# A shuffle moved one step later and cut in two, two weight loads moved ahead of their layer, and fewer filler matmuls

## The chip, the cores and the metric

The kernel runs on 1 core of one Trainium2 chip. Its time is the device time of that core in microseconds (us). Engines are named as the profile names them: PE is TensorE (the matmuls), PEld its weight loads, DVE is VectorE, ACT is ScalarE, POOL is GpSimd, SP is SyncE, which here only issues DMAs.

## The reference, cut to what matters

Four layers follow one another on x of shape (8, 256, 512), each added to its input after a layer norm:

```python
x = x + _L0_xattn_ref(_layernorm(x), ctx, ctx, encoding, Wq, bq, Wk, bk, Wv, bv, Wm, bm)
x = x + _L0_ffn_ref(_layernorm(x), ...)      # 64 experts, the top 6 of each row
x = x + _L1_xattn_ref(_layernorm(x), ctx, Wq, bq, Wk, bk, Wv, bv, Wo, bo)
x = x + _L1_ffn_ref(_layernorm(x), w1, w3, w2, wr)
```

The two attention layers have 16 heads of 16 channels over 512 positions. Only the first one turns its queries and keys by a rotary encoding, in which neighbouring channels change places:

```python
q = t * freqs[0] + rotate_half(t) * freqs[1]          # first attention layer alone
scores = einsum('bdhn,bdhm->bhnm', q, k) / sqrt(HD)
prob = softmax(scores); x = einsum('bhnm,bdhm->bdhn', prob, v)
out = einsum('oi,bin->bon', Wm, x) + bm
```

The last layer computes, for each of the 2048 rows, gates over 8 routes from wr and a hidden row from w1, w3 and w2, and sums the gated rows by route:

```python
route_probs = softmax(xr @ wr.T); routes_k, indices_k = top_k(route_probs, 2)
gates = routes_k / sum(routes_k)
h = silu(silu(xr @ w1.T) @ w3.T) @ w2.T
for k in range(2): out = out.at[indices_k[:, k]].add(gates[:, k:k+1] * h)
```

## The kernel before, in words

The program is four stages, each a block of its own whose engines all start together: `attention` with the tag a0, `mixture` (m0), `attention` with the tag a1, and `routed_sum` (m1). X stays in on-chip memory throughout.

**Attention.** The main loop has 8 batches of 16 steps. A batch has four quarters ("quads") of four heads, and each quarter four steps, numbered `at` 0 to 3. With s the step in its batch, at is s mod 4. The order of each engine's work is written out by hand in its own `step` function; engines meet only through semaphores.

In one step PE does, twice over (once for each pair of heads): two matmuls of shifted scores (`a0st`, L628), two of plain scores (`a0sc`, L607) for the step 8 ahead, and one piece of other work: either the product with the values (`weigh`, L642) or half a "unit" (`unit_half`, L552). The plain scores go through a ring of three banks; the matmul of one bank waits until the maximum of what stood there three uses before has been taken (`ring_free`). In the first step of a quarter PE also turns the row maxima of a finished quarter (`turn_max`, L614), which takes a place in the same ring.

DVE takes the maxima of the plain scores (`maximum`, L855), four in each step, over 512 columns each. In the first batch of a0 it has one small instruction of the layer norm's moments behind each maximum (`moments`); at s = 2 of every later batch it inverts the sums of the batch before (L954).

A unit is one projection of 128 channels. UNITS gives two of them to each quarter: k1 and q1 of the next batch in quarter 0, v0 and v1 in quarter 1, k0 and q0 of the batch after next in quarter 2, o0 and o1 of the batch before in quarter 3. The first unit of a quarter leaves PSUM in step at = 1 and the second in step at = 3, by ACT (`project_out`, L748, writes `qf`). For a unit of q or k in a0, DVE then shuffles its channels (`shuffle_unit`, L847, `shuf` from `qf`), and POOL multiplies, adds and cuts the result in two parts (`rotate_and_cut`, L1022 to L1042, seven instructions), which SP stacks by six DMAs (`load_stacks`, L401) where the scores read them. POOL starts on k1, q1, k0 and q0 at s = 2, 6, 10 and 12; SP loads the stacks at s = 6, 10, 14 and at s = 0 of the next batch. Each engine does its instructions in order, so SP's row maxima (`store_row_max`, L437), which the shifted scores of the next quarter wait for, stand behind the stacks. In a1 there is no shuffle: `rotary` is false.

Ahead of the loop nine units and the scores of the first 8 steps are made; their shuffles are `shuffle_unit` calls that stay.

**The end of an attention stage.** The last output product needs the last quarter's values, which DVE divides and SP and ACT place by DMA (`place_last`, L408). PE does the half of the product that needs them last (c = 1), and ahead of it twelve filler matmuls of 512 columns that compute nothing that is used (`keep_warm`, L653).

**The last layer.** m1 goes through 16 tiles of 128 rows: PE turns a normalised tile (L1681), multiplies it by wr (`m1small`, L1706) and by w1 (`m1first`, L1713), later by w3 (`m1second`, L1690). PE waits for wr and w1 ahead of its first tile (`weights_in[0]`), and for w3 and w2 ahead of the first product with w3. SP issues the four loads (L1663) as the stage's first work. At the stage's start DVE normalises tile 0 (L1798), and does the moments of the last tiles (`rest_at_once`, L226 to L213) before its first maximum (L1806).

Of the kernel before, what the change touches and what calls it, by code (L numbers as in the profile page):

```python
# [236 lines left out]
def attention(nc, tag, dram, X, mem, scale, rows, collected, norm, following, start_on_pool=None):  # L237
# [7 lines left out]
    with ExitStack() as ctx:  # L245
# [173 lines left out]
        def _(sp):  # L419
# [94 lines left out]
            def body(b):  # L514
                for s in range(STEPS):
# [7 lines left out]
                    if (b, s) == (1, 0) and "gate_w" in dram:  # L523

                        sp.dma_start(mem["gate_w"][:], dram["gate_w"]).then_inc(mem["gate_in"], 16)
# [20 lines left out]
        def _(pe):  # L546
# [279 lines left out]
        def _(dve):  # L826
# [21 lines left out]

            def maximum(gs, j):
                q, nt = gs // MT, gs % MT  # L850
                if nt == 0 and j == 0 and q >= 2:
                    dve.wait_ge(t_made, q - 1)
                dve.wait_ge(sc_made, QUAD * gs + j + 1)
                col = 8 * (j % 2) + 4 * (j // 2) + nt
                dve.tensor_reduce(mx[q % 2][:, col:col + 1], sc[:, sc_use[gs, j] % BANKS, :], AX.X, ALU.max,  # L855
                                  negate=True).then_inc(max_set, 1)
# [76 lines left out]
            def unit_out(unit, bank=misc):  # L933
# [3 lines left out]
                if name in QK:  # L937
                    shuffle_unit(name, b)
                elif name[0] == "o":
# [34 lines left out]
            def step(g):  # L974
# [125 lines left out]
def mixture(nc, d, X, mem, norm):  # L1100
# [6 lines left out]
    with ExitStack() as ctx:  # L1107
# [129 lines left out]
        def _(pe):  # L1237
# [56 lines left out]
            for t in range(AHEAD):  # L1294
                turn(t)
                if t == 0:
                    pe.wait_ge(mem["gate_in"], 16)
                    logits_of(0)
# [299 lines left out]
def routed_sum(nc, d, X, mem, norm, out):  # L1598
# [6 lines left out]
    with ExitStack() as ctx:  # L1605
# [9 lines left out]
        w1, w3, w2 = (sb(n, [128, KT, N], F32) for n in ("w1", "w3", "w2"))  # L1615
        wr = sb("wr", [128, KT, R_N], F32)
# [18 lines left out]
        weights_in = [sem(f"weights_in{n}") for n in range(2)]  # L1635
# [25 lines left out]
        def _(sp):  # L1661
            for n, t, name in ((0, wr, "wr"), (0, w1, "w1"), (1, w3, "w3"), (1, w2, "w2")):
                sp.dma_start(t[:], d[name]).then_inc(weights_in[n], 16)  # L1663
# [10 lines left out]
        def _(pe):  # L1674
# [24 lines left out]
            def tile(kt, t):  # L1699
# [18 lines left out]
                if kt == 1:  # L1718

                    pe.wait_ge(weights_in[1], 32)  # L1720
# [7 lines left out]
            pe.wait_ge(weights_in[0], 32)  # L1728
# [114 lines left out]
def program(nc, d, out):  # L1843

    with ExitStack() as ctx:
# [9 lines left out]
        for name in ("passed", "moments_chain", "made", "gate_in"):  # L1855
# [9 lines left out]
        attention(nc, "a1", layers[1], X, mem, 0.25, Collected(nc, ctx, X, mem), True, norms["a1"], norms["m1"])  # L1865
# [60 lines left out]
```

## Time and profile before

| what | value |
|---|---|
| time before, median of 3 runs | 1720.25 us (1717.31 to 1724.14) |
| the profiled execution's own time | 1720.74 us |
| its span, first to last instruction | 1719.0 us |
| mean granted TensorE clock | 0.983 |
| busy in the span: PE, DVE, ACT, POOL | 96%, 62%, 49%, 43% |
| stage a0 (s = 0 of its loop to its last L628) | 55.98 to 509.84 us |
| stage a1 (the same) | 1079.08 to 1530.58 us |
| stage m1 (first DVE instruction to the end) | 1548.56 to 1719 us |

A busy share is an average over stages with different limits. PE is busy nearly all of the time, so a change is worth what it takes from the time in which PE works or stands still; idle time of another engine costs nothing unless PE waits for it. Times in rows are from the span's start.

### The profile page before, as it was taken

Reading aid. Unit: us, or ns where it says so; the run is one execution under the profiler, and the core shown is the slowest. Engines: PE = TensorE matmul, PEld = TensorE weight load, DVE = VectorE, ACT = ScalarE, POOL = GpSimd, SP = SyncE. Lnnn points to the kernel's source line nnn. Section 1 sums busy time; section 2 is a strip of 40 time slices with the busy share of each in tenths; the row PEclk is TensorE's granted clock in tenths of the full one; section 3 lists DMA queues with packets and bytes.
Section 4 is the critical chain, followed back from the end, with each engine's and each line's share of the span. In section 5 each row is a group of like instructions: output and inputs, shape, how many; then the busy total and the mean of one; then the engine's idle time right before and its main releaser. Section 6 shows DMA issues by size and latency. Waiting matters only on the chain. (4 is left out here: it accounts for less than half of the span.)

```text
span 1719.0 us, 30476 instructions
## 1 busy us (share of the span) xinstructions
PE 1652.4 (96%) x10568; PEld 790.0 (46%) x10568; DVE 1072.2 (62%) x2232; ACT 847.0 (49%) x1653; POOL 746.9 (43%) x669
## 2 busy tenths in 40 slices
PE   9899999999998999999999978899999999998998
PEld 5333333333334554788877843233332333336764
DVE  5987888788875773222222258687788787863221
ACT  1377777777673331222222210577766777653443
POOL 5847665756102776211111147867766643000000
PEclk9899999999999999999999988899999999999999
DMA  7544555355317301899999767889678835204000
GB/s 201 81 90 102 113 114 108 86 112 103 60 32 258 98 26 27 273 352 350 349 348 346 254 212 132 147 157 164 144 161 160 162 85 101 64 13 160 0 0 12
DMA packets 121229, 247.51 MB, mean 144 GB/s; under 512 B 24466, under 2 KB 25874, under 8 KB 120724
## 3 DMA queue, kind: packets, MB, share of 16 engines
q1 hardware_dynamic: 90804, 186.21, 40.6%
q0 software_dynamic: 20480, 42.04, 11.9%
q10 hardware_dynamic: 9824, 17.70, 2.9%
q8 instruction: 70, 1.15, 0.3%
q14 instruction: 51, 0.42, 0.1%
HBM read 153.05 MB, written 40.47 MB: 113 GB/s over the span
## 5 line engine op out<-in xcount | busy, mean ns | idle before, releaser
L855 DVE TENSOR_REDUCE a1mx<-a1sc 128x1 f32<-128x512 f32 x512 | 331.5, 683 | 87.1 <-PE a1sc L607 86.7
L855 DVE TENSOR_REDUCE a0mx<-a0sc 128x1 f32<-128x512 f32 x512 | 328.1, 684 | 76.0 <-PE a0sc L607 75.7
L794 ACT ACTIVATE a0probs<-a0st 128x512 f32<-128x512 f32 x512 | 277.7, 595 | 145.5 <-PE a0st L628 143.7
L794 ACT ACTIVATE a1probs<-a1st 128x512 f32<-128x512 f32 x512 | 277.7, 594 | 140.2 <-PE a1st L628 137.4
L1339 PEld LDWEIGHTS m0up<-m0gxT,m0w 128*128 128x128 f32 x1536 | 181.4, 192 | 31.6 <-issue 31.6
L1339 PE MATMUL m0up<-m0gxT,m0w 128*128 128x128 f32 x1536 | 182.0, 275 | 1.6 <-ACT m0gxT L1404 1.6
L1584 POOL DMA_INDIRECT m0gx<-token_rows,m0tokens x64 | 61.0, 954 | 238.3 <-PE m0tp L1318 227.7
L642 PE MATMUL a0o_ps<-a0probs,a0vz 128*32 128x512 f32 x1024 | 137.2, 608 | 0.2 <-ACT a0probs L794 0.2
L642 PE MATMUL a1o_ps<-a1probs,a1vz 128*32 128x512 f32 x1024 | 136.6, 605 | 0.2 <-ACT a1probs L794 0.2
L628 PE MATMUL a1st<-a1qst,a1kst 49*128 49x512 f32 x512 | 130.2, 502 | 4.9 <-DMA a1qst<-a1mrow 4.8
L138 POOL DMA_INDIRECT X<-expert_rows,index x72 | 112.9, 1568 | 49.7 <-DMA X<-expert_rows,index 34.1
L628 PE MATMUL a0st<-a0qst,a0kst 49*128 49x512 f32 x512 | 129.9, 500 | 4.6 <-DMA a0qst<-a0mrow 4.6
L1411 ACT ACTIVATE m0sg<-m0up 128x128 f32<-128x128 f32 x64 | 17.8, 278 | 235.2 <-PE m0up L1339 235.2
L628 PEld LDWEIGHTS a1st<-a1qst,a1kst 49*128 49x128 f32 x512 | 48.6, 184 | 179.8 <-ACT a1probs L794 138.6
L628 PEld LDWEIGHTS a0st<-a0qst,a0kst 49*128 49x128 f32 x512 | 48.5, 184 | 179.4 <-ACT a0probs L794 139.5
L607 PE MATMUL a1sc<-a1kst,a1qst 48*128 48x512 f32 x512 | 121.9, 425 | 6.1 <-DVE a1mx L855 4.1
L607 PE MATMUL a0sc<-a0kst,a0qst 48*128 48x512 f32 x512 | 122.8, 420 | 4.4 <-DVE a0mx L855 2.0
L1539 DVE TENSOR_TENSOR m0hx<-m0up,m0sg 128x128 f32<-128x128 f32 x64 | 18.7, 292 | 155.2 <-ACT m0sg L1412 155.2
L1574 POOL DMA_INDIRECT table<-m0choices,index x96 | 95.9, 999 | 44.6 <-issue 27.3
L1531 DVE TENSOR_SCALAR m0eo<-m0down,m0tokens 128x512 f32<-128x512 f32 x64 | 48.0, 750 | 73.7 <-PE m0down L1328 70.9
L1022 POOL TENSOR_TENSOR a0shuf<-a0shuf,a0sin_t 128x512 f32<-128x512 f32 x30 | 38.5, 1283 | 110.1 <-DVE a0shuf L847 110.1
L607 PEld LDWEIGHTS a1sc<-a1kst,a1qst 48*128 48x128 f32 x512 | 61.1, 188 | 30.2 <-DVE a1mx L855 13.7
(273 smaller groups left out, 2555.6 us busy)
## 6 DMA issues: line engine op xcount, KB each, us to landing
m0w<-in_gate_up SPq DMA_DIRECT2D x64, 768.0 KB, 6.2
m0w<-in_down SPq DMA_DIRECT2D x64, 256.0 KB, 6.8
expert_rows<-m0eo ACTq DMA_DIRECT2D x64, 256.0 KB, 7.3
a0kst<-a0halves SPq DMA_DIRECT2D x96, 128.0 KB, 4.5
a1kst<-a1halves SPq DMA_DIRECT2D x96, 128.0 KB
a0qst<-a0halves SPq DMA_DIRECT2D x93, 128.0 KB, 4.4
a1qst<-a1halves SPq DMA_DIRECT2D x93, 128.0 KB, 5.2
m0w<-in_down SPq DMA_DIRECT2D x64, 128.0 KB, 8.5
```

The lines of the kernel that those rows point to most:

```text
L138: pool.indirect_dma_start(out=self.X[:, CT * b + t, :], out_offset=None, in_=self.mem["expert_rows"], in_offset=self.offset(CT * b + t, k) ...
L607: pe.matmul(sc[:, sc_use[gs, 2 * pair + e] % BANKS, :], qst[p][at:at + SCORE_K, i, 128 * nt:128 * (nt + 1)], kst[p][at:at + SCORE_K, i, :] ...
L628: pe.matmul(st[:, (n + e) % BANKS, :], kst[p][at:at + SHIFT_K, i, 128 * mt:128 * (mt + 1)], qst[p][at:at + SHIFT_K, i, :], start=True, sto ...
L642: mm = pe.matmul(o_ps[32 * j:32 * (j + 1), :], vz[b % 2][:, mt, QUAD * quad + j, :], probs[g % PROBS][:, j, :], start=(mt == 0), stop=(mt ...
L794: nc.scalar.activation(probs[g % PROBS][:, 2 * pair + e, :], st[:, n % BANKS, :], ACT.Exp, scale=scale).then_inc(exp_set, 1)
L855: dve.tensor_reduce(mx[q % 2][:, col:col + 1], sc[:, sc_use[gs, j] % BANKS, :], AX.X, ALU.max, negate=True).then_inc(max_set, 1)
L1022: pool.tensor_tensor(sh, sh, sin_t[:], ALU.mult).then_inc(pool_chain, 1)
L1339: mm = pe.matmul(wide[p][:, 128 * m:128 * (m + 1)], w1[r][:, k, 128 * m:128 * (m + 1)], gxT[p][:, k, :], start=(k == 0), stop=(k == KT - 1))
L1531: dve.tensor_scalar(eo[p][:], down[p][:], weight_of, None, ALU.mult).then_inc(eo_set, 1)
L1539: dve.tensor_tensor(hx[p][:, 0, :], wide[p][:, 128:256], sg[:, 0, :], ALU.mult)
L1574: pool.indirect_dma_start(out=table, out_offset=bass.IndirectOffsetOnAxis(index[:, t, k:k + 1].bitcast(U32), 0), in_=choices[:, t, k, :], ...
L1584: pool.indirect_dma_start(out=gx[e % GATHERED][:], out_offset=None, in_=token_rows, in_offset=bass.IndirectOffsetOnAxis(tokens[:, e, 0:1]. ...
```

## The change

Three parts. First, in a0 the shuffle of a q or k unit of the main loop no longer stands behind the step in which ACT writes the unit, but in the next step, as two shuffles of 256 columns, one behind the second and one behind the fourth maximum (`shuffle_half`). The mark that POOL waits for comes with the second half. Second, the loads of wr and w1 move from the start of m1 to the beginning of the last batch of a1; the two tensors are made ahead of a1 and live through it. Their semaphore is the one that the gate weights of m0 use, under a new name. Third, the fillers at the end of each attention stage go from twelve to nine.

```diff
@@ attention, SP, body(b)
+                    if (b, s) == (B - 1, 0) and collected:
+                        for name in ("wr", "w1"):
+                            sp.dma_start(mem[name][:], dram[name]).then_inc(mem["ahead_in"], 16)
@@ attention, PE, end of the stage
                 if c == 1:
-                    keep_warm(st[:, 1, :], 12, N)
+                    keep_warm(st[:, 1, :], 9, N)
@@ attention, DVE
+            def shuffle_half(unit, h):
+                if rotary and unit is not None and unit[0] in QK:
+                    m, some = number(*unit), slice(h * N // 2, (h + 1) * N // 2)
+                    if h == 0:
+                        dve.wait_ge(qf_set, m + 1)
+                        own(dve)
+                    shuffled = dve.stream_shuffle(shuf[m % 2][:, some], qf[m % 2][:, some], [n ^ 4 for n in range(32)])
+                    if h == 1:
+                        shuffled.then_inc(shuf_set, 1)
...
@@ attention, DVE, unit_out
-                if name in QK:
-                    shuffle_unit(name, b)
-                elif name[0] == "o":
+                if name[0] == "o":
@@ attention, DVE, step, behind maximum(gs, j) and next(moments, None)
+                    if j % 2 and at == 2:
+                        shuffle_half(unit_of(b, quad, 0), j // 2)
+                    if j % 2 and at == 0 and g > 0:
+                        shuffle_half(unit_of((g - 1) // STEPS, (quad - 1) % QUADS, 1), j // 2)
@@ routed_sum
-        w1, w3, w2 = (sb(n, [128, KT, N], F32) for n in ("w1", "w3", "w2"))
-        wr = sb("wr", [128, KT, R_N], F32)
+        w1, wr = mem["w1"], mem["wr"]
+        w3, w2 = (sb(n, [128, KT, N], F32) for n in ("w3", "w2"))
...
-            for n, t, name in ((0, wr, "wr"), (0, w1, "w1"), (1, w3, "w3"), (1, w2, "w2")):
-                sp.dma_start(t[:], d[name]).then_inc(weights_in[n], 16)
+            for t, name in ((w3, "w3"), (w2, "w2")):
+                sp.dma_start(t[:], d[name]).then_inc(weights_in, 16)
...
-            pe.wait_ge(weights_in[0], 32)
+            pe.wait_ge(mem["ahead_in"], 48)
```

DVE in batch 1 of a0, from its first k1 shuffle to its k0 shuffle; L855 are the maxima, L847 the shuffle, L954 the inverse at s = 2. Before:

```order
L847 STREAM_SHUFFLE a0shuf<-a0qf 128x512
L855 TENSOR_REDUCE a0mx<-a0sc 128x1 x4
L954 RECIPROCAL a0rden<-a0den 128x64
L855 TENSOR_REDUCE a0mx<-a0sc 128x1 x4
L847 STREAM_SHUFFLE a0shuf<-a0qf 128x512
L855 TENSOR_REDUCE a0mx<-a0sc 128x1 x24
L847 STREAM_SHUFFLE a0shuf<-a0qf 128x512
```

And now, where L870 are the maxima, L860 the half shuffles and L967 the inverse:

```order
L860 STREAM_SHUFFLE a0shuf<-a0qf 128x256
L870 TENSOR_REDUCE a0mx<-a0sc 128x1 x2
L860 STREAM_SHUFFLE a0shuf<-a0qf 128x256
L967 RECIPROCAL a0rden<-a0den 128x64
L870 TENSOR_REDUCE a0mx<-a0sc 128x1 x6
L860 STREAM_SHUFFLE a0shuf<-a0qf 128x256
L870 TENSOR_REDUCE a0mx<-a0sc 128x1 x2
L860 STREAM_SHUFFLE a0shuf<-a0qf 128x256
L870 TENSOR_REDUCE a0mx<-a0sc 128x1 x22
```

A whole shuffle ahead of four maxima has become two halves with a pair of maxima before each; the inverse at s = 2 now stands directly behind a half.

DVE in batch 0 of a0, steps 3 to 5, where the instructions between the maxima are the moments (L203 to L213, on 128x12). Before:

```order
L200 TENSOR_SCALAR a0err<-a0var 128x12
L847 STREAM_SHUFFLE a0shuf<-a0qf 128x512
L855 TENSOR_REDUCE a0mx<-a0sc 128x1
L203 TENSOR_SCALAR a0rstd<-a0err 128x12
L855 TENSOR_REDUCE a0mx<-a0sc 128x1
L207 TENSOR_TENSOR a0err<-a0rstd 128x12
L855 TENSOR_REDUCE a0mx<-a0sc 128x1
L210 SCALAR_TENSOR_TENSOR a0err<-a0err,a0var 128x12
L855 TENSOR_REDUCE a0mx<-a0sc 128x1
L213 SCALAR_TENSOR_TENSOR a0rstd<-a0err,a0rstd 128x12
```

And now:

```order
L200 TENSOR_SCALAR a0err<-a0var 128x12
L870 TENSOR_REDUCE a0mx<-a0sc 128x1
L203 TENSOR_SCALAR a0rstd<-a0err 128x12
L870 TENSOR_REDUCE a0mx<-a0sc 128x1
L207 TENSOR_TENSOR a0err<-a0rstd 128x12
L860 STREAM_SHUFFLE a0shuf<-a0qf 128x256
L870 TENSOR_REDUCE a0mx<-a0sc 128x1
L210 SCALAR_TENSOR_TENSOR a0err<-a0err,a0var 128x12
L870 TENSOR_REDUCE a0mx<-a0sc 128x1
L213 SCALAR_TENSOR_TENSOR a0rstd<-a0err,a0rstd 128x12
L860 STREAM_SHUFFLE a0shuf<-a0qf 128x256
```

The shuffle of q1 left the place ahead of step 4's first maximum; its second half is now behind step 4's last one.

SP around the start of the last batch of a1 (L447 and L449 store a quarter's values, L437 row maxima). Before:

```order
L437 DMA a1qst<-a1mrow 1x8x128 x2
L447 DMA a1den<-a1u 32x1x64
L449 DMA a1scr_u<-a1u 128x512
L447 DMA a1den<-a1u 32x1x64
L449 DMA a1scr_u<-a1u 128x512
L437 DMA a1qst<-a1mrow 1x8x128 x2
```

And now:

```order
L437 DMA a1qst<-a1mrow 1x8x128 x2
L447 DMA a1den<-a1u 32x1x64
L449 DMA a1scr_u<-a1u 128x512
L529 DMA wr<-in_wr 128x32
L529 DMA w<-in_w 128x2048
L447 DMA a1den<-a1u 32x1x64
L449 DMA a1scr_u<-a1u 128x512
L437 DMA a1qst<-a1mrow 1x8x128 x2
```

The two loads stand between the stores of step 13 of batch 6 and those of step 1 of batch 7.

## Rows read from the trace of the kernel before

**Rows 1.** Timeline around m1's start: start us, us, engine, line, operation, tiles, [idle before].

```profile
1549.26 0.66 PE L1681 MATMUL m1tp<-ident,m1xl 128*128 128x128 f32 x4 [1.88 <-DVE m1xl L1798]
...
1549.95 0.59 ACT L1756 COPY m1xT<-m1tp 128x512 f32<-128x512 f32 x1 [15.99 <-PE m1tp L1681]
...
1553.23 0.16 DVE L213 SCALAR_TENSOR_TENSOR m1rstd<-m1err,m1rstd 128x4 f32<-128x4 f32 x1
...
1554.34 1.88 PE L1706 MATMUL m1small<-m1wr,m1xT 128*128 128x8 f32 x8 [4.42 <-DMA m1w<-in_w]
...
1556.33 0.17 DVE L1806 TENSOR_REDUCE m1nmax<-m1small 128x1 f32<-128x8 f32 x1 [2.93 <-PE m1small L1706]
...
1556.90 1.28 ACT L1775 ACT_TABLE_LOAD   x1
```

**Rows 2.** Chain of waits, the first two tiles of m1: start us, us, what.

```profile
1556.21 5.58 PE m1first L1713 x32
...
1562.94 1.06 PE m1small L1706 x8
1563.99 3.67 PE m1first L1713 x32
```

**Rows 3.** Busy time by stretch, m1's start; the seventh column is the granted TensorE clock.

```profile
1553.00:1554.00 1.00, 0.00 (x0) 0.00 (x0) 0.33 (x3) 0.00 (x0) 0.00 (x0) 0.61 0.97 401
...
1560.00:1561.00 1.00, 1.00 (x11) 1.00 (x10) 0.00 (x0) 0.00 (x0) 0.00 (x0) 0.98 1.05 408
```

**Rows 4.** Instructions of the weights of m1: how long their three large loads took.

```profile
DMA to landing us min/median/max: 5.1/8.2/10.5
```

**Rows 5.** Busy time by stretch, a1's last batch; the last two columns are DMA share, GB/s.

```profile
1480.00:1485.00 5.00, 5.00 (x40) 1.47 (x37) 4.75 (x8) 3.27 (x7) 0.00 (x0) 1.00 0.01 3
```

**Rows 6.** Timeline, the fillers at the end of a1.

```profile
1534.96 10.57 PE L653 MATMUL a1st<-a1wk 128*128 128x512 f32 x24
```

**Rows 7.** Busy time by stretch beside these fillers, with DMA share and GB/s last.

```profile
1541.50:1545.00 3.50, 3.50 (x10) 1.52 (x8) 0.00 (x0) 0.00 (x0) 0.00 (x0) 1.00 0.00 0
```

**Rows 8.** Timeline of PE, steps 10 and 14 of a batch of a0 and of a1.

```profile
215.57 0.50 PE L628 MATMUL a0st<-a0qst,a0kst 49*128 49x512 f32 x2
...
229.85 0.50 PE L628 MATMUL a0st<-a0qst,a0kst 49*128 49x512 f32 x2
...
1291.14 0.50 PE L628 MATMUL a1st<-a1qst,a1kst 49*128 49x512 f32 x2
...
1305.03 0.50 PE L628 MATMUL a1st<-a1qst,a1kst 49*128 49x512 f32 x2
```

**Rows 9.** Timeline, step 10 of the same a0 batch, behind the k0 shuffle.

```profile
216.93 2.46 DVE L855 TENSOR_REDUCE a0mx<-a0sc 128x1 f32<-128x512 f32 x4
...
217.58 0.58 PE L607 MATMUL a0sc<-a0kst,a0qst 48*128 48x512 f32 x2
```

**Rows 10.** Timeline of DVE, the inverse at s = 2 of batch 3.

```profile
247.88 0.53 DVE L954 RECIPROCAL a0rden<-a0den 128x64 f32<-128x64 f32 x1
```

**Rows 11.** Timeline, steps 3 to 6 of batch 0 of a0.

```profile
78.93 0.71 DVE L847 STREAM_SHUFFLE a0shuf<-a0qf 128x512 f32<-128x512 f32 x1
...
79.90 0.80 PE L628 MATMUL a0st<-a0qst,a0kst 49*128 49x512 f32 x2 [4.19 <-DMA a0qst<-a0mrow]
...
87.50 1.27 POOL L1042 TENSOR_TENSOR a0halves<-a0qf,a0halves 128x512 f32<-128x512 f32 x1
...
87.98 0.82 DVE L207 TENSOR_TENSOR a0err<-a0rstd 128x12 f32<-128x12 f32 x1
...
90.69 0.15 DVE L207 TENSOR_TENSOR a0err<-a0rstd 128x12 f32<-128x12 f32 x1
```

**Rows 12.** Timeline, q0's stacks in batches 0 and 4, and the scores of batch 4's quarter 1.

```profile
70.17 3.77 SPq L401 DMA_DIRECT2D a0qst<-a0halves  x6
...
292.02 3.78 SPq L401 DMA_DIRECT2D a0qst<-a0halves  x6
...
307.72 0.50 PE L628 MATMUL a0st<-a0qst,a0kst 49*128 49x512 f32 x2
```

More of the change, by code:

```diff
@@ L523, in body @@
                     if (b, s) == (1, 0) and "gate_w" in dram:
-                        sp.dma_start(mem["gate_w"][:], dram["gate_w"]).then_inc(mem["gate_in"], 16)
+                        sp.dma_start(mem["gate_w"][:], dram["gate_w"]).then_inc(mem["ahead_in"], 16)
+                    if (b, s) == (B - 1, 0) and collected:
+                        for name in ("wr", "w1"):
+                            sp.dma_start(mem[name][:], dram[name]).then_inc(mem["ahead_in"], 16)
                     if s == 1 and b >= 1:
@@ L1296, in _ @@
                 if t == 0:
-                    pe.wait_ge(mem["gate_in"], 16)
+                    pe.wait_ge(mem["ahead_in"], 16)
                     logits_of(0)
@@ L1633, in routed_sum @@
         acc = pb("acc", [R_N, N], F32)
-        weights_in = [sem(f"weights_in{n}") for n in range(2)]
+        weights_in = sem("weights_in")
         xl_set, turned, xT_set = sem("xl_set"), sem("turned"), sem("xT_set")
@@ L1718, in tile @@
                 if kt == 1:
-                    pe.wait_ge(weights_in[1], 32)
+                    pe.wait_ge(weights_in, 32)
                 if kt >= 1:
@@ L1854, in program @@
         }
-        for name in ("passed", "moments_chain", "made", "gate_in"):
+        for name in ("passed", "moments_chain", "made", "ahead_in"):
             mem[name] = ctx.enter_context(nc.semaphore(name))
@@ L1864, in program @@
         mixture(nc, d, X, mem, norms["m0"])
-        attention(nc, "a1", layers[1], X, mem, 0.25, Collected(nc, ctx, X, mem), True, norms["a1"], norms["m1"])
+        mem["w1"] = ctx.enter_context(nc.sbuf_tensor("w1", [128, KT, N], F32))
+        mem["wr"] = ctx.enter_context(nc.sbuf_tensor("wr", [128, KT, R_N], F32))
+        attention(nc, "a1", layers[1] | {k: d[k] for k in ("w1", "wr")}, X, mem, 0.25, Collected(nc, ctx, X, mem), True, norms["a1"], norms["m1"])
         routed_sum(nc, d, X, mem, norms["m1"], out)
```

## The prediction

> **What bounds the kernel now.** I read the page's shares first, then the chain of waits, then the timeline at the three places that the change touches, and last the busy time by stretch for the clock and the DMAs. TensorE (PE) is busy nearly throughout, and the chain through the last layer is PE instructions but for one load: so only time in which PE stands still, runs at half clock or does fillers can be won.
>
> Three such places are touched. At m1's start PE is idle 4.42 us for w1 [rows 1]; behind that the granted clock has fallen (0.61 in one microsecond, back at 0.98 seven later [rows 3]), so the first tile's products take 1.88 and 5.58 us where the second tile's take 1.06 and 3.67 [rows 1, 2]. At the end of both attention stages stand 10.57 us of fillers [rows 6]. In a0's loop, which differs from a1's by the shuffles, steps 10 to 14 of the two loops can be laid side by side.
>
> **The weights loaded ahead.** In m1 the turn ends at 1549.92 and ACT's copy at 1549.95 + 0.59 = 1550.54 [rows 1]. With w1 there, the product with wr starts at about 1550.58 instead of 1554.34: 3.76 us. If the clock stays up, that tile's two products take 1.06 + 3.67 = 4.73 instead of 1.88 + 5.58 = 7.46: 2.7 more. The first product then ends at 1555.31. What is late next is VectorE: its moments end at 1553.39, so its maximum comes 2.9 us sooner than at 1556.33, and ACT's table load, which now ends at 1558.18, ends at 1555.3 [rows 1]: level with PE. I take 6.4 us.
>
> Does the clock stay up? Now PE is idle 1.88 us, works 0.66, is idle 4.42, and the clock falls near that gap's end [rows 1, 3]. After the change the second gap is 0.66. At the bounds: 3.7 (falls all the same) to 6.5.
>
> The Trainium skill ("TensorE: Matmul & The Clock Gate", section "HAM oscillation — how this bites in real kernels") prices half clock as the throttled time times one half. By it the seven microseconds [rows 3] would be worth 3.5, and the sum below would be 0.8 us lower; the rows' own 2.7 is less, since PE was idle in the first of them.
>
> w3 and w2 now head SP's queue; of the three large loads in a row now the second landed 8.2 us behind its issue and the third 10.5 [rows 4]. They are due when the second tile's first product is done, which moves from 1563.99 + 3.67 = 1567.66 [rows 2] to about 1561.3. With one load fewer before it w2 lands some 8.2 us behind the stage's first instructions at 1549, near 1557.5: hidden, by about 4 us.
>
> The two loads go out in a1's last batch, between the stores of step 13 and those of step 1. The DMA engines stand at a share of 0.01 there [rows 5], and the first of the three large loads took 5.1 us [rows 4]; the next DMA behind it on SP's queue is a step or more later. Cost 0; were it in the way of the row maxima, up to its 5.1 us, once.
>
> **The fillers.** 24 records in 10.57 us are 0.44 each, two to a filler [rows 6]. Three fillers are 6 x 0.44 = 2.64 us, in each of two stages: 5.3. PE goes from them straight to the product that needs the last values. That DMA is what would be late next: the engines moved nothing from 1541.5 on [rows 7], and the fillers now would end at 1545.53 - 2.64 = 1542.9, 1.4 us behind. a0's end has the same shape. I take 5.3; if a landing mark came later than 1.4 us behind its last byte, the rest is lost: 2.6 at worst.
>
> **The shuffle, in batches 1 to 6.** From step 10 to step 14 a0 takes 229.85 - 215.57 = 14.28 us, a1 1305.03 - 1291.14 = 13.89 [rows 8]. a1 has the same work there but no shuffles: k0's and q0's together cost 0.39, about 0.19 each. There are 6 pairs k1, q1 (batches 1 to 6; in batch 0 see below) and 6 pairs k0, q0: 12 x 0.39 = 4.7 if all of it goes, none if the halves cost as much.
>
> What the halves cost: no row has one of 256 columns. Bounds are half of 0.71 and all of it [rows 11]; I take 0.45, nearer half. A pair of maxima takes 2.46 / 2 = 1.23 us of VectorE when back to back [rows 9], and half a step of a1 13.89 / 8 = 1.74 [rows 8], turned maxima included; without those some 0.4 us are idle behind each pair. A half then makes it late by 0.05 to 0.1, two halves by 0.15. How late may it be? In step 10 the four maxima begin 0.67 late, and the scores matmul takes 0.58 instead of its usual 0.40 [rows 9]: 0.67 cost 0.18, so about 0.5 is free. The halves fit. At a quarter's first step there is more room, as the turned maxima give VectorE a longer pause. But at s = 2 the inverse, 0.53 [rows 10], now stands right behind the second half: 0.15 + 0.53 = 0.68 late, 0.18 lost. That eats k1's gain in 6 batches: 4.7 - 6 x 0.19 = 3.6. With a half at 0.71, k0's gain goes too: 2.4; below, nothing more than 4.7.
>
> **The shuffle, in batch 0.** Here it stood in a pause: q1's ran 78.93 to 79.64, while PE waited 4.19 us, until 79.90, for row maxima [rows 11]. Its second half now comes behind step 4's last maximum, about 87. POOL, whose last instruction on q1 began at 87.50, starts on q1 only there and ends near 96. That matters by the small moments instructions: while POOL works, one takes 0.82 and ends with POOL's instruction (87.98 + 0.82 = 88.80, 87.50 + 1.27 = 88.77); once POOL is idle the same takes 0.15 [rows 11]. Before, four of them fell beside POOL after PE had restarted; now those between 83 and 87 are free of it and the six behind are not. Two more of them at 0.67 are 1.3 us, and the lateness is packed into three half steps where VectorE is already full; I take +1.6. Bounds: 0 (the freed ones pay) and 6 x 0.67 = 4.0.
>
> The Trainium skill ("SBUF — State Buffer", section "Who interferes with whom") has that VectorE and GpSimd share a port pair as a lock for a whole instruction, not a split of bandwidth. It speaks against this part of the change: with it each small instruction behind 87 costs up to a POOL instruction, without it this term would be 0 and the sum 1.6 us lower. The rows above are on its side.
>
> **What the later shuffle does to POOL, SP and the row maxima.** A whole shuffle ended 0.7 us into its step, the second half ends a step (13.89 / 4 = 3.5) in: POOL starts and ends 2.8 us later. q0's stacks, issued at 292.02, go out at 294.8. In batch 0 the same queue order (stacks at 70.17, context, row maxima) had its row maxima landed by 79.90, 9.7 us later [rows 11, 12]. Added: 294.8 + 9.7 + about 1 for the values stored between = 305.5. They are due at 307.72 [rows 12], less 0.4 for the faster steps: 1.8 us in hand. Hidden.
>
> **The sum.** -6.4 (weights) - 5.3 (fillers) - 3.6 (shuffle, batches 1 to 6) + 1.6 (batch 0) = -13.7. The profiled execution took 1720.74 us, of them 1719.0 span; it lies 0.5 above the median of the three runs. 1720.7 - 13.7 = 1707.0 us.
>
> **The rivals.**
> The clock falls in m1's start all the same. For it: three PE pieces in a few microseconds are a thin load there, and PE is idle 1.88 before the first. Against it: the long gap of 4.42 is gone, and the fall came late in it. Then 2.7 us stay: 1709.7.
>
> The shuffle part pays nothing: a half costs near a whole one, the inverse waits for its stores, which also land 2.8 us later, and batch 0 loses its 4.0. For it: the whole loop gain is 4.7 at best. Against: a half has half the columns. 1720.7 - 11.7 = 1709.0, with the full 4.0 as loss 1713.0.
>
> Everything pays: 6.5 for the weights, all of 4.7, batch 0 free: 1704.2; with one fall of the clock fewer elsewhere, worth 2.7 as here, 1701.5.
>
> Slower: the row maxima of quarter 1 land too late in each of the 6 batches, as they do in batch 0, with its wait of 4.19 us. 6 x 4.2 = 25 us: 1732. It decides from 1.8 us more delay on POOL's or SP's queue than I reckon, and outweighs all gains from 13.7 / 6 = 2.3 us of wait in each batch. Against it: the 9.7 us are from a place where the queue was as full.
>
> **How the numbers follow.** The forecast 0.55, the clock 0.12, no gain from the shuffle 0.16, everything pays 0.13, the late row maxima 0.04. 0.5% is 8.6 us, about what a measurement of this kernel can tell from no change: faster means under 1711.7. The first, second and fourth case lie below, the third partly (0.10 of 0.16), minus 0.06 for the spread of runs, 1717.3 to 1724.1 now: faster 0.84, same 0.12, slower 0.04. The range: 1701 (everything) to 1713 (no gain from the shuffle, and the spread).
>
> **What would show it.** In m1: no wait for w1, the first tile's product with w1 at 3.67, clock 1.00, the second tile's product with wr about 6.4 us sooner behind the turn. Fillers: 18 records in 7.9 us, and no idle behind them. In a0: steps 10 to 14 at 13.9, steps 2 and 3 unchanged in sum, steps 5 to 7 of batch 0 longer. A PE wait for row maxima at the first step of quarter 1 in batches 1 to 6, or a half shuffle of 0.7, would make it wrong, as would a clock of 0.5 behind m1's start.

## The result and the profile after

The changed kernel takes 1713.87 us (median of 8 runs, 1710.53 to 1715.29), the kernel before 1721.05 us (8 runs, 1717.31 to 1724.14). The ratio is 0.9955, with an interval of 0.9944 to 0.9966. The gain is clear of the noise, but it is 7.2 us where 13.7 were forecast, and the time lies above the range of 1701 to 1713. It is also 0.45%, less than the 0.5% that the prediction set as its line for faster. The profiled execution took 1715.29 us, so it is the slowest of the eight, and the pair of profiles shows 5.4 us of difference.

The head of the page after:

```profile
span 1713.6 us, 30504 instructions
PE 1648.7 (96%) x10556; PEld 787.6 (46%) x10556; DVE 1074.1 (63%) x2284; ACT 846.3 (49%) x1653; POOL 747.8 (44%) x669
```

Where those 5.4 us come from, by the first and last product of shifted scores of each loop (L632; L628 before), in us:

| stretch | before | after | difference |
|---|---|---|---|
| to a0's loop | 55.98 | 55.14 | -0.8 |
| a0, batch 0 | 67.41 | 68.69 | +1.3 |
| a0, batch 1 | 56.76 | 61.06 | +4.3 |
| a0, batches 2 to 5 | 227.38 | 225.15 | -2.2 |
| a0, batches 6 and 7 | 102.31 | 102.00 | -0.3 |
| a0's last L632 to a1's first | 569.24 | 570.16 | +0.9 |
| a1's loop | 451.50 | 451.08 | -0.4 |
| a1's last L632 to the end of the span | 188.42 | 180.32 | -8.1 |

Batch 1 of a0 alone gives back more than all its other batches win.

**Batch 1 of a0.** VectorE (DVE) around its inverse, L967, and PE behind it, after (start us, us, engine, line, operation, tiles, [idle before and who ended it]):

```profile
134.69 0.44 DVE L860 STREAM_SHUFFLE a0shuf<-a0qf 128x256 f32<-128x256 f32 x1
137.20 0.55 DVE L967 RECIPROCAL a0rden<-a0den 128x64 f32<-128x64 f32 x1 [2.08 <-DMA a0scr_u<-a0u]
137.67 2.41 DVE L870 TENSOR_REDUCE a0mx<-a0sc 128x1 f32<-128x512 f32 x4
...
138.36 0.79 PE L611 MATMUL a0sc<-a0kst,a0qst 48*128 48x512 f32 x1 [1.59 <-DVE a0mx L870]
139.08 1.93 PE L646 MATMUL a0o_ps<-a0probs,a0vz 128*32 128x512 f32 x8
```

The inverse waits 2.08 us for the store of the last values (`scr_u`), the maxima queue behind it, PE stands 1.59 us for one of them, and then runs at half clock: the product with the values takes 1.93 us, and 1.07 elsewhere. The granted clock after (seventh column; the eighth and ninth are DMA share and GB/s):

```profile
137.00:138.00 1.00, 0.00 (x0) 0.00 (x0) 0.80 (x2) 1.00 (x3) 0.92 (x2) 1.00 0.00 0
...
138.00:145.00 7.00, 6.64 (x27) 1.98 (x27) 3.75 (x8) 1.31 (x3) 5.58 (x5) 0.52 0.32 95
```

1.6 us of standstill and half of some 6.8 us at half clock make 5.0 us, about what this batch is longer than the 56.0 it takes where nothing waits (below).

Why the store is late stands on SP's queue. After, around the start of batch 1 at 123.83 (L401 are q0's stacks, L421 context, L525 the gate weights, L447 and L449 the stores, and L470 the load of what they stored, which waits for the same landing as the inverse):

```profile
126.70 3.75 SPq L401 DMA_DIRECT2D a0qst<-a0halves  x6
130.50 0.58 SPq L421 DMA_DIRECT2D a0context<-in_ctx  x1
131.12 0.51 SPq L525 DMA_DIRECT2D gate_w<-in_gate_w  x1
131.75 0.59 SPq L447 DMA_DIRECT2D a0den<-a0u  x1
132.38 0.44 SPq L449 DMA_DIRECT2D a0scr_u<-a0u  x1
...
137.17 1.28 SPq L470 DMA_DIRECT2D a0att<-a0scr_u  x2
```

And before, where the batch starts at 123.39:

```profile
123.47 4.86 SPq L401 DMA_DIRECT2D a0qst<-a0halves  x6
...
130.25 0.44 SPq L449 DMA_DIRECT2D a0scr_u<-a0u  x1
...
134.29 1.28 SPq L470 DMA_DIRECT2D a0att<-a0scr_u  x2
```

```profile
134.36 0.55 DVE L954 RECIPROCAL a0rden<-a0den 128x64 f32<-128x64 f32 x1
```

The stacks wait for POOL, and everything behind them in the queue waits with them. Measured from the batch's start they go out 2.87 us into the batch instead of 0.08. The inverse now has to wait until 4.82 us behind the issue of `scr_u`. The rows of before show how little room there was. In this batch L470 waits for nothing but the stores, and it goes out at 134.29, 0.07 us ahead of the inverse at 134.36. In batch 2 of the same trace it goes out at 188.79, 2.3 us ahead of the inverse. In batches 2 to 5 of the changed kernel the same wait is there, small; the first and the last of the four (the view names no DMA here, but the wait goes in e6 too):

```profile
196.38 0.55 DVE L967 RECIPROCAL a0rden<-a0den 128x64 f32<-128x64 f32 x1 [0.18 <-issue]
...
365.37 0.55 DVE L967 RECIPROCAL a0rden<-a0den 128x64 f32<-128x64 f32 x1 [0.59 <-issue]
```

Step 3 of these batches takes 3.53 to 3.93 us instead of 3.33. In a second profile of the same a0 code (e8, below) batch 1 has the same wait, 2.05 us, but only 3.4 us at half clock behind it, and takes 59.60 us.

**Steps 10 to 14** of batch 2, PE, after; they answer to [rows 8]:

```profile
220.04 0.50 PE L632 MATMUL a0st<-a0qst,a0kst 49*128 49x512 f32 x2
...
233.93 0.51 PE L632 MATMUL a0st<-a0qst,a0kst 49*128 49x512 f32 x2
```

13.89 us: what a1 takes, 0.39 less than before.

**The start of m1**, after, which answers to [rows 1] and [rows 2]:

```profile
1549.39 0.66 PE L1698 MATMUL m1tp<-ident,m1xl 128*128 128x128 f32 x4 [1.88 <-DVE m1xl L1815]
...
1550.81 1.30 PE L1723 MATMUL m1small<-wr,m1xT 128*128 128x8 f32 x8 [0.77 <-ACT m1xT L1773]
1551.97 5.18 PE L1730 MATMUL m1first<-m1xT,w 128*128 128x128 f32 x32
...
1558.31 1.06 PE L1723 MATMUL m1small<-wr,m1xT 128*128 128x8 f32 x8 [0.73 <-ACT m1xT L1773]
```

And its clock (granted clock in the seventh column, as above):

```profile
1551.00:1552.00 1.00, 1.00 (x9) 1.00 (x8) 0.83 (x6) 0.00 (x0) 0.00 (x0) 0.71 1.00 410
1552.00:1553.00 1.00, 1.00 (x6) 1.00 (x7) 0.83 (x6) 0.00 (x0) 0.00 (x0) 0.50 1.00 410
...
1555.00:1556.00 1.00, 1.00 (x12) 1.00 (x11) 0.75 (x6) 0.42 (x1) 0.00 (x0) 1.00 0.99 279
```

The wait for w1 is gone, the fall of the clock is not. From the turn to the second tile's `m1small` it is 8.92 us, against 1562.94 - 1549.26 = 13.68 before [rows 1, 2]: 4.8 gained. w3 and w2 are hidden, as forecast: no product of the first tiles waits for them.

**The fillers** of a1, which answer to [rows 6], and what follows them:

```profile
1537.66 7.99 PE L657 MATMUL a1st<-a1wk 128*128 128x512 f32 x18
...
1545.58 1.06 PE L556 MATMUL a1misc<-a1rfull,a1wo 128*32 128x512 f32 x8
```

2.58 us less than 10.57, and no idle behind them. The two weight loads cost nothing in a1's last batch: it takes 47.1 us in both profiles.

### The profile page after: what moved, and what is told of

Its sections match the earlier page's. It is cut to its first block and busy times, and to the rows that moved or that the text cites. A ratio compares the mean times of both kernels' runs of the same rounds, so it can differ in the third digit from the quotient of the medians.

```text
span 1713.6 us, 30504 instructions
## 1 busy us (share of the span) xinstructions
PE 1648.7 (96%) x10556; PEld 787.6 (46%) x10556; DVE 1074.1 (63%) x2284; ACT 846.3 (49%) x1653; POOL 747.8 (44%) x669
## 5 line engine op out<-in xcount | busy, mean ns | idle before, releaser
L870 DVE TENSOR_REDUCE a1mx<-a1sc 128x1 f32<-128x512 f32 x512 | 331.5, 683 | 87.0 <-PE a1sc L611 85.9
L870 DVE TENSOR_REDUCE a0mx<-a0sc 128x1 f32<-128x512 f32 x512 | 328.7, 683 | 80.4 <-PE a0sc L611 78.0
L646 PE MATMUL a0o_ps<-a0probs,a0vz 128*32 128x512 f32 x1024 | 140.7, 622 | 0.2 <-ACT a0probs L798 0.2
L632 PE MATMUL a1st<-a1qst,a1kst 49*128 49x512 f32 x512 | 130.1, 501 | 6.5 <-DMA a1qst<-a1mrow 6.4
L632 PE MATMUL a0st<-a0qst,a0kst 49*128 49x512 f32 x512 | 131.2, 506 | 3.9 <-DMA a0qst<-a0mrow 3.9
L632 PEld LDWEIGHTS a0st<-a0qst,a0kst 49*128 49x128 f32 x512 | 48.9, 186 | 180.6 <-ACT a0probs L798 141.3
L632 PEld LDWEIGHTS a1st<-a1qst,a1kst 49*128 49x128 f32 x512 | 48.6, 184 | 181.2 <-ACT a1probs L798 138.8
L611 PE MATMUL a0sc<-a0kst,a0qst 48*128 48x512 f32 x512 | 119.3, 426 | 6.4 <-DVE a0mx L870 4.4
L1591 POOL DMA_INDIRECT table<-m0choices,index x96 | 96.5, 1005 | 44.6 <-issue 27.6
```

Source lines behind the costliest of these rows:

```text
L611: pe.matmul(sc[:, sc_use[gs, 2 * pair + e] % BANKS, :], qst[p][at:at + SCORE_K, i, 128 * nt:128 * (nt + 1)], kst[p][at:at + SCORE_K, i, :] ...
L632: pe.matmul(st[:, (n + e) % BANKS, :], kst[p][at:at + SHIFT_K, i, 128 * mt:128 * (mt + 1)], qst[p][at:at + SHIFT_K, i, :], start=True, sto ...
L646: mm = pe.matmul(o_ps[32 * j:32 * (j + 1), :], vz[b % 2][:, mt, QUAD * quad + j, :], probs[g % PROBS][:, j, :], start=(mt == 0), stop=(mt ...
L1591: pool.indirect_dma_start(out=table, out_offset=bass.IndirectOffsetOnAxis(index[:, t, k:k + 1].bitcast(U32), 0), in_=choices[:, t, k, :], ...
```

## The experiments

**The three parts alone.** e1 adds to the kernel before only the loads (`if (b, s) == (B - 1, 0) and collected:` in SP's body), e2 only the fillers (`keep_warm(st[:, 1, :], 9, N)`), e3 only the shuffle; e4 is the changed kernel with the shuffle put back:

```diff
-                if name[0] == "o":
+                if name in QK:
+                    shuffle_unit(name, b)
+                elif name[0] == "o":
...
-                    if j % 2 and at == 2:
-                        shuffle_half(unit_of(b, quad, 0), j // 2)
-                    if j % 2 and at == 0 and g > 0:
-                        shuffle_half(unit_of((g - 1) // STEPS, (quad - 1) % QUADS, 1), j // 2)
```

> The kernel before with only the loads of wr and w1 moved ahead. Theory A (the missing 6.5 us of the changed kernel lie in a0's loop: the shuffle part costs 2 to 4 us instead of giving 2): -4.8 to -6.4 us, the lower end where the clock still falls behind m1's start; from the turn of tile 0 to the second tile's product with wr 8.9 us or less instead of 13.7. Theory B (the loads in a1's last batch take back part of it): less than -3 us, and a1's last batch longer than 48.5 us.

> The kernel before with only nine fillers instead of twelve, in both stages. Theory A: -5.3 us, 18 records in 7.9 us and no idle behind them, twice. Theory C (the fillers' time is lost again behind a0, where the profile of the changed kernel has 3.5 us more from a0's end to a1's first step): -2 us or less, with more half clock between 550 and 1080.

> The kernel before with only the shuffle part. Theory A: +2 to +4 us, batch 1 of a0 at 60 to 61 us instead of 56.8, with a VectorE wait of about 2 us for the stores ahead of the inverse at its step 2, batches 2 to 5 at 56.2. Theory D (the shuffle part gives its 2 us and batch 1 was an accident of one profile): -2 us, batch 1 near 56.5.

> The changed kernel with the shuffle back in its old place and whole: loads ahead and nine fillers alone. Theory A: 1710 to 1711, faster than the changed kernel by 2 to 4 us, which is -10 to -11.7 us against before. Theory D: 1715 to 1716, slower than the changed kernel by 2 us.

| kernel | median us | ratio to before | interval |
|---|---|---|---|
| e1, weights | 1717.98 | 0.9973 | 0.9961 to 0.9985 |
| e2, fillers | 1716.08 | 0.9968 | 0.9956 to 0.998 |
| e3, shuffle | 1722.57 | 1.001 | 1.0001 to 1.002 |
| e4, weights and fillers | 1711.79 | 0.9946 | 0.9934 to 0.9958 |

The weights bring 4.6 us ((1 - 0.9973) times 1721), the fillers 5.5, the shuffle costs 1.7: together 8.4, near the 7.7 of the change (0.0045 times 1721). The intervals are some 2 us to either side, so the shuffle alone costs between 0.2 and 3.4 us; the changed kernel against e4 gives 2.1. e1's expectation missed in part: 4.6 us is just short of its 4.8 to 6.4, and its profile needs 10.54 us from the turn to the second tile's `m1small`, not 8.9. e3's profile has the same stop in batch 1, 61.05 us, so it belongs to the shuffle alone:

```profile
137.15 0.55 DVE L963 RECIPROCAL a0rden<-a0den 128x64 f32<-128x64 f32 x1 [2.07 <-DMA a0scr_u<-a0u]
```

In e4's profile the clock does not fall in m1, with the same instructions there:

```profile
1546.64 1.03 PE L1721 MATMUL m1small<-wr,m1xT 128*128 128x8 f32 x8 [0.77 <-ACT m1xT L1771]
1547.53 3.82 PE L1728 MATMUL m1first<-m1xT,w 128*128 128x128 f32 x32
```

From the turn at 1545.22 to the next tile's `m1small` at 1552.51 it is 7.29 us, which would be the 6.4 forecast. So that case exists, but of the twelve profiles with the loads ahead and nothing added in m1 only e4's and e11's show it. The stretch from the turn to the next tile's `m1small` takes 7.29 us in these two, 8.9 in five (3.4 us at half clock) and 10.4 to 10.5 in the other five (6.8 us).

**Is it the gate load?** e5 is the changed kernel with the load of the gate weights at (1, 12) instead of (1, 0), out of the way of the stores.

> The changed kernel with the load of m0's gate weights moved on SP from step 0 to step 12 of batch 1 of a0. It stands right ahead of the stores that the inverse waits for, in batch 1 alone. Theory A1 (the one load more in the queue makes batch 1 the bad one): VectorE's wait ahead of the inverse falls from 2.1 to under 0.8 us, batch 1 from 61.1 to about 56.4, no clock fall there, -3 to -5 us against the changed kernel. Theory A2 (batch 1 is late because POOL is late out of batch 0, whatever the load): the wait stays at 1.5 or more, batch 1 at 60 or more.

The wait ahead of the inverse is 1.77 us instead of 2.08, batch 1 takes 60.56, the time is 1712.35 (0.9941, 0.9926 to 0.9957). The gate load is 0.3 us of the wait, and the rest stays: this theory falls.

**Is it the stacks on the queue, or the inverse's place?** e6 has the stacks of q0 loaded at s = 2, behind the stores and the row maxima; e7 the inverse at s = 3.

```diff
@@ e6
-        LOADED = {6: ("k1", 1), 10: ("q1", 1), 14: ("k0", 2), 0: ("q0", 1)}
+        LOADED = {6: ("k1", 1), 10: ("q1", 1), 14: ("k0", 2), 2: ("q0", 1)}
@@ e7
-                if s == 2 and b >= 1:
+                if s == 3 and b >= 1:
```

> The changed kernel with SP's stacks of q0 issued at step 2 of the next batch instead of step 0, behind the values' stores and the row maxima. Theory A (queue order on SP behind a later POOL): no wait of VectorE ahead of the inverse in any batch, batches 1 to 5 at 56.0, and in batch 0 the wait for row maxima of 3.5 us goes too; -6 to -9 us against the changed kernel. Theory E (the DMA engines themselves are full there, whatever the order): the waits stay within 0.5 us of what they are.

> The changed kernel with VectorE's inverse one step later (s = 3). Theory A: the wait of 2.1 us in batch 1 and those of 0.2 to 0.6 in batches 2 to 5 go, batch 1 near 56.2; -4 to -6 us against the changed kernel; batch 0 stays as it is. Theory F (the reciprocals' way through SP, POOL and the output product is as tight): a new PE wait at quarter 3, no gain.

e6: 1704.23 us (0.9902, 0.9887 to 0.9918), the best so far and faster than both kernels. e7: 1710.52 us (0.9939, 0.9922 to 0.9957). e6 gains 9.6 us on the changed kernel, a little more than expected. In e6 and e7 alike the wait is gone, and batches 1 to 5 take 55.87 to 56.0 us. SP's queue and the inverse in e6, batch 1:

```profile
124.56 0.45 SPq L449 DMA_DIRECT2D a0scr_u<-a0u  x1
125.05 1.41 SPq L437 DMA_DIRECT2D a0qst<-a0mrow  x2
126.59 3.84 SPq L401 DMA_DIRECT2D a0qst<-a0halves  x6
...
131.06 0.54 DVE L967 RECIPROCAL a0rden<-a0den 128x64 f32<-128x64 f32 x1
```

e6 is faster than e7 by more than the inverse: its batch 0 takes 65.13 us, e7's 68.66. The wait of 4.19 us for row maxima in batch 0 [rows 11] came from this queue too. After, and then in e6, the row maxima's place (the view puts two pairs of them, 11 us apart, in one row of 12.56 us):

```profile
69.35 3.77 SPq L401 DMA_DIRECT2D a0qst<-a0halves  x6
...
73.80 12.56 SPq L437 DMA_DIRECT2D a0qst<-a0mrow  x4
79.11 0.79 PE L632 MATMUL a0st<-a0qst,a0kst 49*128 49x512 f32 x2 [3.49 <-DMA a0qst<-a0mrow]
```

```profile
64.63 1.43 SPq L437 DMA_DIRECT2D a0qst<-a0mrow  x2
...
69.04 3.88 SPq L401 DMA_DIRECT2D a0qst<-a0halves  x6
```

In e6 the row maxima go out ahead of the stacks and PE no longer waits for them. But the 3.5 us are not the wait alone: e6's batch 0 also has 6.8 us at half clock where e7's has 13.7. And with whole shuffles the same move brings nothing in batch 0: e4 waits 5.43 us for row maxima there and takes 66.58, e12 (next) does not wait for them and takes 66.80, as PE then waits for maxima of VectorE instead and has 13.7 us at half clock where e4 has 6.8.

**What the halves are worth without that queue.** e12 is e4 with the stacks at s = 2.

> The kernel with q0's stacks at step 2, but with every shuffle whole in its old place: loads ahead, nine fillers and the stacks. Theory A (the moved shuffle is worth 4 us or more once its late POOL meets no queue): 1707 to 1709, slower by 3 to 4 us than with the halves (1704.2); batches 1 to 5 at 56.75 against 55.9, batch 0 about 1.3 faster. Rival (the stacks alone are the gain): 1704 or less.

1713.85 us (0.996, 0.9946 to 0.9974): the later stacks alone bring nothing to the unchanged shuffle, batches 1 to 5 take 56.73 to 57.11. The time is 5 us above the expectation, and batch 0 came out 1.7 us slower than e6's, not 1.3 faster. Against e6 that is 9.6 us more. The two a0 loops, 453.29 and 446.89, account for 6.4 of it: 4.7 in batches 1 to 6 (about 0.8 in each of 1 to 5, 0.4 in batch 6) and 1.7 in batch 0, where e12 also has more time at half clock. The rest lies outside the code that differs; in this pair of profiles 2.4 us of it come behind a1's loop, where m1's start has 6.8 us at half clock in e12 and 3.4 in e6. So in batches 1 to 6 the halves pay all of the 4.7 us once nothing urgent stands behind the stacks; what they pay in batch 0 is less certain, and the whole 9.6 is not theirs. Against e4, which has neither, e6 is 7.6 us faster.

**Why batch 1, and does the wait follow POOL?** e9 shuffles q0 of batch 0 whole and in its old place, e13 k0 and q0 of batch 0; e14 has both halves of every unit behind the second maximum, so that POOL starts earlier; e15 is e14 with the stacks of e6.

```diff
@@ e13 (e9 has the two parts on g == 12 and "q0" alone)
-                    if j % 2 and at == 2:
+                    if j % 2 and at == 2 and not (g == 10):
-                    if j % 2 and at == 0 and g > 0:
+                    if j % 2 and at == 0 and g > 0 and not (g == 12):
...
+                if g == 9:
+                    shuffle_unit("k0", 2)
+                if g == 11:
+                    shuffle_unit("q0", 2)
@@ e14
-                    if j % 2 and at == 2:
-                        shuffle_half(unit_of(b, quad, 0), j // 2)
+                    if j == 1 and at == 2:
+                        for h in range(2):
+                            shuffle_half(unit_of(b, quad, 0), h)
```

(and the same for the second unit.)

> The changed kernel with one shuffle of 26 back in its old place and whole: that of q0 in batch 0 of a0, behind step 11. Theory A3 (batch 1 is the bad one because quarter 3 of batch 0 has no output units and is 1.6 us shorter than the others, so POOL ends q0 later in the next batch than anywhere else): the wait ahead of the inverse in batch 1 falls to about 0.2 us or less, batch 1 to 56.2 to 56.8 us, batches 2 to 5 stay at 56.1 to 56.6; -4 us in the profile, -3 to -4 on the median against the changed kernel. Theory H (batch 1's wait comes from the larger stores and loads there): batch 1 stays near 60.

> The changed kernel, with the shuffles of the third quarter's two units (k and q) of batch 0 made whole in their old places, behind steps 9 and 11; all others in halves as in the changed kernel. Theory C (POOL goes through the units of that quarter in one piece, so the later shuffle of k sets when it ends with q, and that end holds back the stacks of batch 1 on SP's queue and with them the stores that batch 1's inverse waits for): POOL ends the quarter near 124 us instead of 127.9, the wait ahead of the inverse in batch 1 falls from 2.08 to under 0.5 us, batch 1 is 56.2 to 56.8 us instead of 61.06, batches 2 to 5 are unchanged, and the time is 3 to 5 us below the changed kernel. Rival C2 (the wait comes from batch 1's own halves, not from what batch 0 leaves behind): the wait stays at 2 us and the time is within 1 us of the changed kernel.

> The changed kernel with both halves of a unit's shuffle behind the second pair of maxima, one behind the other, so that POOL can start about 1.7 us earlier than in the changed kernel and about 1.1 us later than before. Theory D (the wait ahead of the inverse grows one for one with POOL's delay): in batch 1 it falls from 2.08 to 0.3 to 0.8 us, batch 1 is 56 to 58 us, batches 2 to 5 lose their stretch at steps 3 (0.2 to 0.6 us each); the two halves next to each other cost VectorE 0.88 instead of 0.76, so batches 2 to 5 come to 56.2 to 56.8; time 1 to 5 us below the changed kernel. Rival D2 (it is the cutting in halves, not its lateness, that costs batch 1): the wait stays near 2 us, and the time is that of the changed kernel.

> The kernel with the stacks one unit later and both halves behind the second pair of maxima. If only POOL's delay mattered and the stacks no longer wait for POOL, the earlier halves bring nothing more: batches 1 to 5 stay at 55.9 to 56.3 us and the time is within 2 us of 1704.2 to 1704.7. If the place of the halves beside the maxima is what gives the gain of a0's later steps, batches 1 to 5 rise by 0.3 to 0.7 us each and the time to about 1707.

(e14's edit puts the halves behind the first pair of maxima, `j == 1`, that is behind the second maximum; its expectation calls it the second pair. POOL ends 1.3 us earlier than in the changed kernel by it.)

e9 missed: wait 2.06, batch 1 59.61, 1713.72 us. POOL goes from k0 to q0 in one piece, so k0's later shuffle kept its end where it was (+2.8), and the run could not tell the two theories apart; e13 can. Its inverse and that of e14, with the shuffle ahead:

```profile
138.22 0.44 DVE L860 STREAM_SHUFFLE a0shuf<-a0qf 128x256 f32<-128x256 f32 x1
138.56 0.54 DVE L967 RECIPROCAL a0rden<-a0den 128x64 f32<-128x64 f32 x1
```

```profile
134.27 0.45 DVE L860 STREAM_SHUFFLE a0shuf<-a0qf 128x256 f32<-128x256 f32 x1
...
136.76 0.56 DVE L967 RECIPROCAL a0rden<-a0den 128x64 f32<-128x64 f32 x1 [0.89 <-DMA a0scr_u<-a0u]
```

| kernel | POOL's end on q0, from batch 1's start | wait ahead of the inverse | clock down | batch 1 |
|---|---|---|---|---|
| before | 0.0 | 0 | no | 56.76 |
| e13 | 0.0 | 0 | no | 56.00 |
| e14 | +1.5 | 0.89 | no | 56.68 |
| e5 (gate load later) | +2.8 | 1.77 | 6.8 us | 60.56 |
| e9 | +2.8 | 2.06 | 3.4 us | 59.61 |
| after | +2.8 | 2.08 | 6.8 us | 61.06 |

The wait grows with POOL's delay, about one for one behind the first half microsecond. The halves of batch 1 itself are the same in e13, so the cause lies with what batch 0's third quarter leaves behind. Batch 1 is where it hurts most since the quarter that follows is short in batch 0: its steps 12 to 15 took 12.78 us before, 14.54 in batch 1. So in the kernel before, POOL ended q0 just at the start of batch 1, but 1.7 us ahead of the start of each of batches 2 to 5. And the price jumps: against 56.0 the wait of 0.89 cost 0.7 us, with no fall of the clock, and one of 1.49 in batch 5 of e3 cost 1.4, without one either. Those of 1.8 to 2.1 brought a fall each time and cost 3.6 to 5.1. e9 and the changed kernel have the same wait; 3.4 us more at half clock cost the latter 1.5.

In time e13 is 1712.7 us (0.9947, 0.993 to 0.9963), no clear gain: the profiled run lost in batch 0 (71.94 us, the clock down once more from 94.6) what it won in batch 1. Its expected 3 to 5 us are not shown, its mechanism is. e14 is 1710.58 (0.9933, 0.992 to 0.9946), e15 1704.07 (0.9907, 0.9892 to 0.9921), level with e6: with nothing waiting, no difference shows from the halves' place within the step.

**The clock in m1.** e8 is the changed kernel with 8 unused matmuls ahead of m1's first turn and 3 behind it; e10 is e6 with 3 and 3.

```diff
+            for _ in range(8):
+                pe.matmul(first[1][:, 0, :], ident[:], ident[:], start=True, stop=True)
...
+            for _ in range(3):
+                pe.matmul(first[1][:, 0, :], ident[:], ident[:], start=True, stop=True)
```

> The changed kernel with eight matmuls of 128 columns ahead of m1's first turn and three behind it, as m0 has them, whose result nobody uses. Theory A (PE's thin load at m1's start brings the clock down, 1.6 us in the profile): granted clock 1.00 through m1's start, the first tile's product with w1 at 3.67 in every profile, -1 to -1.6 us on average. Theory G (the fall there comes in some executions only, and the fillers delay the turn): within 0.5 us.

> The kernel with q0's stacks at step 2, with three unused matmuls of 128 columns ahead of m1's first turn and three behind it; eight ahead had held the clock but delayed the turn by 1.1 us. Theory A: clock 1.00 through m1's start, the first tile's product with w1 at 3.7 us instead of 5.1, the turn not delayed, -1 to -1.6 us against the same kernel without them (1704.2). Rival: three are too few, the clock falls as before, within 0.5 us.

In both profiles the clock holds (e10, first tile):

```profile
1542.11 1.03 PE L1723 MATMUL m1small<-wr,m1xT 128*128 128x8 f32 x8
1543.00 3.82 PE L1730 MATMUL m1first<-m1xT,w 128*128 128x128 f32 x32
```

but the medians do not move: 1713.97 us for e8 (0.9953, 0.994 to 0.9966; the eight push the turn back by 1.1 us), 1704.65 for e10 (0.9904, 0.9889 to 0.992) beside e6's 1704.23. Both expected gains missed. The 1.6 us that a held clock shows between two profiles (8.9 against 7.3) do not show in the medians, and with 4 and 5 runs a gain of that size could hide in the spread: inconclusive.

**The small instructions in batch 0.** The prediction expected VectorE's moments to be held up while POOL works. e11 is e6 with k1 and q1 of batch 0 shuffled whole in their old places.

> The kernel with q0's stacks at step 2, with the shuffles of k1 and q1 of batch 0 back in their old places, whole, behind steps 1 and 3. Theory A (port lock: the later q1 puts POOL beside the second half of the moments): steps 5 to 7 of batch 0 at 10.6 us or less instead of 12.9, the small instructions behind 88 us at 0.15 instead of 0.8; -1 to -2 us against 1704.2. Rival (the halves in VectorE's full steps cost it, not POOL): the same small instructions at 0.8 still, steps 5 to 7 unchanged.

After, beside POOL's work on q1, and the same kind of instruction ahead of it:

```profile
84.39 0.16 DVE L210 SCALAR_TENSOR_TENSOR a0err<-a0err,a0var 128x12 f32<-128x12 f32 x1
...
85.78 1.28 POOL L1039 TENSOR_TENSOR a0shuf<-a0shuf,a0sin_t 128x512 f32<-128x512 f32 x1 [4.14 <-DVE a0shuf L860]
86.23 0.85 DVE L207 TENSOR_TENSOR a0err<-a0rstd 128x12 f32<-128x12 f32 x1
```

In e11 POOL is done at 88.6, and from there they are short:

```profile
87.83 0.82 DVE L210 SCALAR_TENSOR_TENSOR a0err<-a0err,a0var 128x12 f32<-128x12 f32 x1
...
91.44 0.16 DVE L213 SCALAR_TENSOR_TENSOR a0rstd<-a0err,a0rstd 128x12 f32<-128x12 f32 x1
```

Steps 6 and 7 go back to 3.33 and 3.34 us from 3.95 and 4.39. Steps 5 to 7 take 11.84 us, not the 10.6 expected, and the batch is 66.93 us instead of 65.13, with more time at half clock in it (some 16 us, 6.8 in e6), and the time is the same: 1703.93 (0.9902, 0.9884 to 0.992). The hold-up of small instructions beside POOL is real, but getting rid of it this way brought nothing.

## Why the prediction was wrong, point by point

- **What the later shuffle does to POOL, SP and the row maxima: this step failed.** The 2.8 us of delay were right (2.87 - 0.08 in batch 1; POOL's end moved by as much), and the row maxima of quarter 1 did stay in time in batches 1 to 6. But that was the only deadline checked on the queue, and only in batch 4. Between q0's stacks and the row maxima stand the stores that the inverse at s = 2 waits for; "about 1 for the values stored between" counted them as load on the queue and not as something with a deadline. The trace of before had it: in batch 1 the load that waits for the same stores went out at 134.29 and the inverse ran at 134.36, so there was about 0.1 us of room for 2.8 us of delay. The forecast had the mechanism among the rivals ("the inverse waits for its stores") at no price of its own, and the slower case named the row maxima instead. Cost: 5.1 us in batch 1 (3.6 in the profiles where the clock was down for 3.4 us), 0.2 to 0.6 in each of the next four.
- **The shuffle, batches 1 to 6.** A half takes 0.44 (0.45 taken), steps 10 to 14 won the 0.39 forecast. The loss of 0.19 per batch at the inverse was wrong: in e6 steps 2 and 3 take 6.66 us against 6.84 before, where they were to stay unchanged. Without the queue batches 1 to 5 win 0.8 each (56.76 to 55.96) and batch 6 0.3, so 4.7 was near the right size, not 3.6; in the changed kernel the waits took it back.
- **The shuffle, batch 0.** +1.3 against +1.6. The mechanism is there: steps 5 to 7 went from 10.6 to 12.5 us, and a small instruction takes 0.85 us and ends with POOL's of 1.28, where it takes 0.16 alone. The Trainium skill, "SBUF — State Buffer", section "Who interferes with whom", has it as a lock for a whole instruction; the trace agrees. That the batch as a whole came so near is partly luck: its half clock (17.1 us against 13.7) and its wait for row maxima (3.49 against 4.19) moved too. That wait was taken as given; it came from the stacks' place in the queue, and with it gone the batch was 3.5 us shorter (e6 against e7), less time at half clock included.
- **The weights.** The wait went as forecast; the term was mis-sized. 6.4 forecast, 4.8 in the profile, 4.6 by e1, since in ten of twelve profiles the clock still falls behind the gaps of 1.88 and 0.77 us ahead of m1's first products. That was a rival with a chance of 0.12 and a loss of 2.7; it was the usual case and cost 1.6 in five profiles and 3.1 to 3.3 in the other five. The page "TensorE: Matmul & The Clock Gate" of the Trainium skill, section "HAM oscillation — how this bites in real kernels", prices a fall at half its time. Here 3.4 us at half clock cost 1.6 and 6.8 us up to 3.3: the traces agree, as they do in batch 1 of a0 (1.5 for 3.4 us more, e9 against the changed kernel).
- **The fillers.** 5.3 forecast, 5.5 by e2, no idle behind them. In the pair of profiles a0's 2.6 us do not show (+0.9 between the two loops). There the clock is down for 36.0 us after and 27.6 before, worth some 4 us; whether fewer fillers have a part in that is not shown (e2 has 27.5 there, and its interval allows 3.4 to 7.6 us in all).
- **The sum.** By the runs of single parts it is -4.6 - 5.5 + 1.7 instead of -6.4 - 5.3 - 2.0. Of the 6.5 us that the forecast was off, the shuffle's wrong sign is 3.7 and the weights are 1.8; the rest is within the intervals of these runs.

What stays open: what decides whether and for how long the clock falls in m1 when the instructions there are the same, and with it the part of the 9.6 us between e6 and e12 that lies outside a0's loop.

## What to carry to other kernels

When a producer is made later, walk the whole queue behind it to the next instruction that waits for any of its entries, not only to the one you have in mind, and do it in the batch with the least room, here the second of a0's loop, behind a short quarter. A wait of 0.9 to 1.5 us on the engine that keeps TensorE fed cost about its length here or less; one of two microseconds also brought the clock down and cost 3.6 to 5.1. A DMA that is not due soon goes behind those that are: moving q0's stacks two steps later made the changed kernel 9.6 us faster, and turned its shuffle part from a loss of about 2 us into a gain (7.6 us for both together, e6 against e4).

## What the hardware showed that was not expected

- A wait of 2.08 us on VectorE, 1.59 on PE, was followed by 6.8 us at half clock (0.50 to 0.52 granted), and nearly the same wait in e9 by 3.4 us; waits of 0.89 (e14) and 1.49 us (batch 5 of e3) by none.
- At m1's start, with the same instructions and the same gaps of 1.88 and 0.77 us on PE, the granted clock fell to 0.50 for 3.4 or 6.8 us in ten of twelve profiles, and stayed full in e4's and e11's. The runs of one kernel lie 2 to 12 us apart, highest to lowest.
- A shuffle of 128x256 takes 0.44 us and one of 128x512 0.71 to 0.77: a half costs more than half, by 0.05 to 0.09.
